# Moving a layer norm two batches ahead in an attention and expert kernel

### Which function is being tuned?

```python
x = x + attention(layernorm(x), Wq, bq, Wk, bk, Wv, bv, Wo, bo)   # 16 heads of 16, rotary, causal
x = x + experts(layernorm(x), router_w, router_b, w_c_fc, b_c_fc, w_gate, b_gate, w_c_proj, b_c_proj)
# layernorm: (x - mean) / sqrt(var + 1e-5) over the 256 channels
# experts: top 2 of 8, capacity 153 tokens per batch and expert, silu(h * g) @ w_c_proj
```

### Which lines change?

The first layer norm of batch b+2 is made during batch b, in step 3: statistics in slot 3.0, the reciprocal root in 3.1, the normalisation in 3.5. Its tokens are loaded at the start of step 1 (of step 2 in batch 0). Batch 1's layer norm stays in step 0 of batch 0.

```diff
@@ sync
-                if u == 0 and g == 0 and there(b, 1, 6):
-                    load_x(b + 1)
+                if u == 0 and g == (1 if b else 2) and there(b, 0, 5):
+                    load_x(b + 2)
@@ vector
-            def next_stats(chain, b):
+            def next_stats(chain, n):
 
-                wait(dve, ld_x, 16 * (b + 2))
+                wait(dve, ld_x, 16 * (n + 1))
                 layer_stats(chain, x_in, stats1, mv1, mv1_done)
+
+            def next_xn(n):
+
+                wait(dve, rs1_done, n + 1)
+                wait(dve, xT_done, 2 * n)
+                normalise(xn, x_in, mv1, rs1, xn_done)
...
-                if (g, u) == (0, 0) and there(b, -1, 6) and not (isinstance(b, int) and b == 0):
-                    next_stats(chain, b)
-                if (g, u) == (0, 5) and there(b, -1, 6):
-                    wait(dve, rs1_done, b + 2)
-                    wait(dve, xT_done, 2 * (b + 1))
-                    normalise(xn, x_in, mv1, rs1, xn_done)
+                if (b, g, u) == (-1, 0, 0):
+                    next_stats(chain, 0)
+                if (b, g, u) == (-1, 0, 5):
+                    next_xn(0)
+                if (b, g, u) == (0, 0, 5):
+                    next_xn(1)
+                if (g, u) == (3, 0) and there(b, 0, 5):
+                    next_stats(chain, b + 2)
+                if (g, u) == (3, 5) and there(b, 0, 5):
+                    next_xn(b + 2)
...
-            next_stats(chain, 0)
+            next_stats(chain, 1)
@@ gpsimd
-                if (g, u) == (0, 1) and there(b, 0, 6):
-                    wait(pool, mv1_done, b + 2)
-                    wait_apart(pool, xn_done, b + 1, pool_passed)
-                    rsqrt(b, mv1, rs1, rs1_done, newton1)
+                if (b, g, u) == (0, 0, 1):
+                    wait(pool, mv1_done, 2)
+                    wait(pool, xn_done, 1)
+                    rsqrt(0, mv1, rs1, rs1_done, newton1)
+                if (g, u) == (3, 1) and there(b, 0, 5):
+                    wait(pool, mv1_done, b + 3)
+                    wait(pool, xn_done, b + 2)
+                    rsqrt(b + 1, mv1, rs1, rs1_done, newton1)
```

### What does the profiler show before the change?

How to read it: one execution, slowest core, us unless ns; L and a number is a source line. 1 busy time by engine, 2 the same in 40 slices (tenths; PEclk the granted TensorE clock), 3 DMA queues, 4 the chain that set the end, 5 groups by cost and what they waited for, 6 DMA issues and landing times. The chain is left out here.

```text
span 1223.9 us, 22765 instructions
## 1 busy us (share of the span) xinstructions
PE 1180.7 (96%) x8356; PEld 1006.6 (82%) x8356; DVE 729.4 (60%) x1560; ACT 480.6 (39%) x988; POOL 675.2 (55%) x948
## 2 busy tenths in 40 slices
PE   5899999999999999988999999999999999999998
PEld 4466767676766676578999999999999999999987
DVE  7878788888888877764433333343333333334876
ACT  2155455545454555542322323333333223232330
POOL 3335342636353540787666555676676665557773
PEclk9999999999999999999999999999999999999999
DMA  5876745555555555343122122131211221224645
GB/s 130 258 246 198 227 122 158 153 145 149 148 146 152 142 147 165 101 141 110 61 70 65 65 71 87 51 105 62 70 61 61 70 66 65 71 78 135 207 125 167
DMA packets 83678, 148.36 MB, mean 121 GB/s; under 512 B 9951, under 2 KB 61044, under 8 KB 79598
## 3 DMA queue, kind: packets, MB, share of 16 engines
q1 hardware_dynamic: 65664, 111.38, 31.5%
q0 software_dynamic: 7936, 26.34, 6.4%
q10 hardware_dynamic: 9968, 9.19, 2.4%
HBM read 93.57 MB, written 53.61 MB: 120 GB/s over the span
## 5 line engine op out<-in xcount | busy, mean ns | idle before, releaser
L1794 POOL TENSOR_TENSOR al<-hid,ah 128x384 fp32r<-128x384 f32 (+1 forms) x168 | 179.9, 1071 | 206.3 <-DVE ah L1641 206.3
L1605 ACT ACTIVATE fc<-ps,b_fc 128x384 f32<-128x384 f32 (+1 forms) x192 | 115.6, 602 | 441.7 <-PE ps L80 437.8
L1748 DVE SCALAR_TENSOR_TENSOR gated<-ps,b_gate,fc 128x384 f32<-128x384 f32 (+1 forms) x192 | 123.2, 642 | 209.9 <-PE ps L80 208.5
L913 DVE TENSOR_REDUCE mx<-ps 128x2 f32<-128x256 f32 (+3 forms) x256 | 205.7, 818 | 27.6 <-PE ps L490 25.5
L490 PE MATMUL ps<-kst,qst 65*128 65x256 f32 (+2 forms) x512 | 145.9, 366 | 4.6 <-DMA kst<-qk_parts 4.6
L672 ACT ACTIVATE probs<-ps 128x512 f32<-128x512 f32 (+1 forms) x256 | 122.3, 545 | 49.4 <-PE ps L508 48.0
L1735 DVE TENSOR_TENSOR o_sb<-ps,b_proj 128x256 f32<-128x256 f32 x80 | 33.9, 424 | 155.7 <-PE ps L80 145.1
L664 ACT ACTIVATE probs<-ps 128x256 f32<-128x256 f32 (+1 forms) x128 | 62.7, 491 | 126.5 <-PE ps L502 125.5
L1568 ACT ACTIVATE hid<-gated 128x384 f32<-128x384 f32 (+1 forms) x192 | 102.7, 535 | 15.3 <-POOL al L1794 9.5
L80 PE MATMUL ps<-xh,wg_hi 128*128 128x384 f32 (+1 forms) x384 | 103.1, 350 | 0.4 <-DVE gated L1748 0.4
L80 PE MATMUL ps<-xl,wg_hi 128*128 128x384 f32 (+1 forms) x384 | 102.8, 349 | 0.0
(11 more groups left out here) (214 smaller groups left out, 2488.3 us busy)
## 6 DMA issues: line engine op xcount, KB each, us to landing
qst<-qk_parts SPq DMA_DIRECT2D x62, 256.0 KB, 4.9
kst<-qk_parts SPq DMA_DIRECT2D x62, 256.0 KB, 5.4
qk_parts<-hilo SPq DMA_DIRECT2D x30, 512.0 KB, 4.3
slot_tokens<-zeros POOLq DMA_DIRECT2D x12, 816.0 KB, 5.8
rows<-slot_tokens SPq DMA_DIRECT2D x24, 384.0 KB, 4.0
slot_outputs<-o_sb SPq DMA_DIRECT2D x72, 128.0 KB, 1.7
raw<-in_wf SPq DMA_DIRECT2D x8, 1024.0 KB, 5.5
raw<-in_wg SPq DMA_DIRECT2D x8, 1024.0 KB, 7.4
```

The source lines that it names most:

```text
L913: V.reduce_max(mx[:, g % 2, 2 * pr:2 * pr + 2, i], both[:, :, 0:P * (i + 1)], AXX)\
L1605: A(fc[:, hc % 2, 0:width], ps[:, FC + hc % 2, 0:width], ACT.Identity, bias=b_fc[:, e, hc:hc + 1]).then_inc(fc_out, 1)
L1748: V.scalar_tensor_tensor(gated[:, hc % 2, 0:width], ps[:, GATE + hc % 2, 0:width], b_gate[:, e, hc:hc + 1], fc[:, hc % 2, 0:width], ALU.ad ...
L1794: G.tensor_tensor(al[:, at, 0:width], hid[:, hc % 2, 0:width], ah[:, at, 0:width].bitcast(F32), ALU.subtract).then_inc(al_done, 1)
```

### How long did it take before?

| what | value |
|---|---|
| time, median of 3 runs | 1225.86 us (1225.7 to 1227.26) |
| profiled execution: its own time, span | 1225.67 us, 1223.9 us |
| TensorE matmuls busy | 1180.7 us, 96% of the span |
| VectorE busy | 729.4 us, 60% |
| GpSimd busy | 675.2 us, 55% |
| ScalarE busy | 480.6 us, 39% |
| row maxima on VectorE (line 913), 256 of them | 205.7 us, 818 ns each |

### Did it help?

Faster: a run takes 0.54% less time than it did.

The changed kernel takes 1221.16 us (median of 22 runs, 1216.79 to 1225.46) against 1226.91 us for the kernel before (22 runs, 1223.24 to 1233.31) in the same comparison. The ratio is 0.9946 with a 95% interval of 0.9933 to 0.9958: 0.54% faster, some 6.6 us (5.2 to 8.2); the medians themselves differ by 5.75 us.

What follows compares the result with a forecast made beforehand. The prediction took TensorE to bound the attention stage; 0.5 us a batch won in step 0 less 0.2 us lost in step 3, over six batches, gave about 2 us and 1223.9 us, range 1220 to 1227 us.

Steps and rivals of the forecast that it cites:

- TensorE bounds the attention, and only its waits for VectorE count: Attention stage: TensorE is busy 180.32 of 182 us, no arithmetic changes, so only TensorE's waits on VectorE can change the time.
- Only 0.55 us a batch was there to be won, by 1.7 us of idle time in 182 us: Attention stage: TensorE's idle time of 1.7 us in a 182 us stretch, about 0.55 us a batch, limits the gain.
- 0.5 us a batch from step 0: Step 0: gain from the logits' wait, 0.4 us each, and a 0.33 us maximum wait mostly covered by matmuls in flight.
- 0.2 us a batch lost in step 3: Step 3: the normalisation overruns its 1.06 us gap by about 0.5 us; some 0.2 us of it lands on TensorE.
- the statistics would cause no stall: Step 3: the statistics fall into a gap of 0.82 us and VectorE catches up before the next projection.
- The sum: Whole kernel: 0.5 - 0.2 = 0.3 us a batch, six batches about 2 us, 0.15% faster, likeliest 1223.9 us.

### Why the forecast had the direction right and the size too small

The main cause: in step 0 of batches 1 to 6 TensorE waited twice for VectorE, which takes its work in order. It waited for row maxima queued behind the statistics, and for a short result at the end of the normalisation: the router's logits queued behind it, or in batch 1, which has no logits yet, the normalised tokens themselves. With both pieces moved to step 3, the lead over the kernel before (how much earlier TensorE starts the same matmul) grew in batch 5 by 0.27 us at slot 0.3 and by 0.68 us at slot 0.7. Over six batches step 0 won 5.27 us, and step 3 gave back 0.65 us, once. With the statistics alone moved, and a GpSimd addition kept from running beside the normalisation, slot 0.3 won 0.27 us in each batch and the wait for the logits stayed, at 0.45 us. With the load alone moved, no step won anything.

**TensorE bounds the attention, and only its waits for VectorE count.** This held for the 4.6 us that the steps show. The same 22765 instructions ran, the busy times agree within 0.3%, TensorE's order is the same, and the gains sit at those two waits. In batch 1 the first of them was VectorE's own wait for a late load: it held up the statistics for 0.24 us, and statistics made in the same slot without that wait cost nothing.

**Only 0.55 us a batch was there to be won, by 1.7 us of idle time in 182 us.** This step failed. Batches 4 to 6 won 0.94 to 0.96 us each. The idle time was counted up to matmul ends that the profile models, and part of the waits lies under matmuls that the trace still counts as running: in batch 5 the weight loads waited 0.67 us for the logits where the matmuls show a gap of 0.47 us. In the 182 us the idle time fell by only 1.26 us, while the lead grew by 2.4 us (1.94 to 4.37). The Trainium skill, page "Perfetto Trace Analysis", section "Identifying the Most-Contended Engine", says that the busy share of the matmuls is not a good measure of how close TensorE is to its limit, because pipelined instructions look smaller in the trace. Here the trace agrees that it is no measure: the matmuls were busy for 180.32 of 182 us, and 2.4 us were won all the same.

**0.5 us a batch from step 0.** The mechanism was right, the term mis-sized: step 0 won 0.73 to 0.96 us a batch. The forecast took 0.4 us for the logits, the mean wait as the matmuls show it; in batch 5 the start times moved by 0.68 us, which is the 0.67 us that the weight loads sat idle. It took most of the 0.33 us wait behind the statistics as covered by matmuls in flight; 0.27 us of it came through. With the statistics made a second time in slot 0.0 of the changed kernel, batches 2 to 6 lost 0.29 to 0.41 us each, which shows the same from the other side.

**0.2 us a batch lost in step 3.** This step failed too. The forecast let the normalisation overrun its gap by 0.5 us, part of which TensorE would pay. It paid nothing in batches 1 to 5. In batch 4 the normalisation took 1.38 us there, not the 1.59 us of slot 0.5 of batch 5 before. It began right after a row maximum, and the eviction of the values behind it (VectorE's copy of what TensorE made) came 0.15 us late (317.74 us against 321.69 - 4.10 = 317.59); the loads' wait right behind the step stayed 0.42 us. That the statistics would cause no stall held for these batches. In batch 0, with fewer pieces of work between the slots, the row maximum of slot 3.1 waited for them, and slot 3.3 came 0.65 us later.

**The sum.** The forecast was 6 x (0.5 - 0.2), about 2 us, hence 1223.9 us, and the largest chance, 0.49, went to a change within 0.2%; faster by more than that had 0.36. The steps show 5.27 - 0.65 = 4.6 us, and the comparison 0.54%, 6.6 us. The time of 1221.16 us is inside the stated 1220 to 1227 us, but the forecast of the gain was less than a third of the measured one.

**What stays open.** Two of the 6.6 us (5.2 to 8.2) are in none of the steps from step 2 of batch 0 on. The kernel with the load alone moved, which wins in no step, came out 2.2 us faster than the kernel before (ratio 0.9982, 0.9967 to 0.9997), which is as much as is missing. So the earlier load may be worth these 2 us at some other place, or they may come from how the executions differ; no run here has the change without the earlier load, and no trace shows the place. In the two profiled executions the changed kernel reached the experts 6.0 us earlier, 1.4 us of that from the start up to the end of batch 0's step 0. There the trace of the kernel before has a granted clock of 0.64 from 36 to 40 us where the changed one has 1.00, and starts its first score matmul at 34.95 us, against 34.01 to 34.39 us in the five other traces; one trace of that kernel can't tell whether its start is always later. In the experts the changed kernel lost 2 us again, with a mean granted clock of 0.94 against 0.98 from 520 to 600 us, so the profiled span fell by only 4.0 us.

### What carries over to other kernels?

When a saturated engine waits for another, read the size of the wait from the idle time of its weight loads or from the shift of its starts, not from the gap between modelled matmul ends: in batch 5 the loads' 0.67 us and the shift of 0.68 us agreed here, and the matmuls' 0.47 us was short; behind the statistics the loads' 0.33 us stood against a shift of 0.27 us. Look for the short result that the saturated engine needs next, and at what stands right in front of it in the other engine's queue: each of the two pieces, 1.4 to 1.6 us of work that nobody needs yet, cost nothing in step 3 of batches 1 to 5, where VectorE had idle time, and 0.65 us in batch 0, where the statistics made a row maximum late. When part of a chain moves, look at what the freed engine then does earlier, for it can collide with what stayed behind: with the load, the statistics and the root moved and the normalisation left behind, a GpSimd addition ran beside the normalisation and the kernel was 0.56% slower than before.

### What did the runs show of the hardware that was not expected?

A fp32 normalisation on VectorE (128x256, from SBUF to SBUF, two scalars per partition) is held up while GpSimd adds two fp32 tensors in SBUF. These are the timelines of VectorE and GpSimd around batch 4's slot 0.5 in the kernel that moves the load, the statistics and the root but leaves the normalisation in slot 0.5:

```profile
275.69 3.21 DVE L807 TENSOR_SCALAR xn<-x_in,mv,rs 128x256 f32<-128x256 f32 x4
...
275.79 1.99 POOL L1085 TENSOR_TENSOR xr<-xr,bo_all 128x1024 f32<-128x1024 f32 x1 [6.17 <-DMA xr<-in_x]
```

and this, from the instructions of the normalised tile in that kernel, 200 to 410 us, shows one normalisation at min, median and max (ns):

```profile
L807 DVE TENSOR_SCALAR xn<-x_in,mv,rs x16: 399/401/2237, 214.4 to 401.2; 128x256 f32<-128x256 f32 x16
```

In each of four batches one of four instructions grew from 0.40 us to between 1.95 and 2.24 us, about the length of the addition, and the other three were not slowed. With the addition moved to slot 2.1, the four together took 1.37 us. A VectorE addition with both inputs in SBUF was held up too: that of the rotary embedding (128x512) took 2.15 to 2.16 us beside GpSimd's addition, in both kernels, and 0.68 us without it from batch 1 on. The Trainium skill, page "SBUF — State Buffer", section "SBUF: two separate sides", says that VectorE in a two-port mode and GpSimd take a shared pair of ports in turn, one blocked for the whole instruction of the other; the 2.24 us beside an addition of 1.99 us agree. Which of the two came first can't be read off the recorded starts: in the lines above VectorE's start stands 0.1 us ahead of GpSimd's, and VectorE was still the one held up. The row maxima, which read PSUM, were not slowed: in the changed kernel one that ran beside the addition took 1.23 us, and one at 304.19 us without it took 1.23 us too.
